# A two-layer graph network: reordered opening and x1 stage, work moved between GpSimd, ScalarE and VectorE, another closing

### Which function is being tuned?

```
x: 16 x 1024 x 256 (f32); adj: 16 x 1024 x 1024 (i32, zeros and ones, symmetric, ones on the diagonal)
# layer 0
e_k   = leaky(einsum('bid,bjd->bij', x * a_k, x), 0.2)     # one per edge kind
alpha = sigmoid(where(adj == k + 1, e_k, -max))
x1    = layernorm(x + einsum('bij,bjd->bid', alpha, x) + bias)
# layer 1, H = 4 heads of F = 64
Wh    = (x1 @ W).reshape(b, n, H, F)
e     = leaky(e_src[:, :, None, :] + e_dst[:, None, :, :], 0.2)
alpha = softmax(where(adj > 0, e, -1e9), axis=2)
out   = layernorm(x1 + elu(einsum('bijh,bjhf->bihf', alpha, Wh)))
```

### What does the change do?

In the opening (batch 0) VectorE builds the near edges of tiles 0 to 6 and the far edges of tiles 1 to 3 (before: near 0 to 3; the rest on ScalarE); the leak of tile 1 stands ahead of the mask of tile 0, its banks are given back after the maximum alone, and ScalarE copies the low x ahead of the high part of tile 1. The squares of W are summed by a product with one column.

In the x1 stage of batch 1 the low part of tile 0 is made by VectorE from the unshifted alpha, without ScalarE's second pass and GpSimd's subtraction; the sum banks are freed by `free_sum` ahead of the leak and the mask; the old heads' Relu and sum with x1 are one VectorE operation per tile, in place of a ScalarE and four GpSimd operations. The late edges move behind the high part of tile 1, and the old heads' exponential from tile 2 to tile 3.

The high part of the next x is copied by ScalarE in two halves (heads 1 and 2, step 3), no longer by VectorE. In batch 1 the adjacency checks run in pairs. In the closing head 2 is divided inside ScalarE's Relu and exponential, tile by tile; statistics are split at 192 columns; the root is ScalarE's, the reciprocal VectorE's; the check of the sums reads the inverses; ScalarE issues the last store itself.

```
+BY_VECTOR = ((0,), (4, 5))
+    FAR_BY_VECTOR = 3
...
-                elif part == 3:
+                elif part == 3 and b == 0:
                     split_alpha(b, 0)
...
-                if half >= 3:
-                    cut = slice((half - 3) * RT * H // 4, (half - 2) * RT * H // 4)
-                    pool.wait_ge(relu_ready, b + 1)
-                    nc.gpsimd.tensor_tensor(out_heads[:, cut], heads[:, cut, 0:F], x1_heads[:, cut], ALU.add).then_inc(relu_added, 1)
-                    return
...
-                if later(b):
+                if later(b) and t == 0:
+                    nc.scalar.activation(high, own, ACT.Identity, bias=ones[:, 0:1]).then_inc(alpha_high, 1)
+                elif later(b):
...
+                elif part >= 2:
+                    cut = slice((part - 2) * RT // 2, (part - 1) * RT // 2)
+                    act.wait_ge(x_rows_in, b * 16 + 16)
+                    act.wait_ge(summed, b * RT)
+                    nc.scalar.activation(x_parts[:, 0, cut], x_rows[:, cut], ACT.Copy).then_inc(next_x_high, 1)
...
                 for t in range(2, RT):
-                    high_alpha(b, t - 1)
                     if b == 0 and t == 2:
                         copy_x_low(0)
                         copy_x_low(1)
+                    high_alpha(b, t - 1)
                     if later(b) and t == 2:
-                        for late in LATE_EDGES[1:]:
+                        for late in LATE_EDGES:
                             late_edge(b, late)
                     squash(b, t)
...
-                    if t == 2:
+                    if t == 3:
                         finish_last(0)
-                    elif t == 3:
-                        finish_last(1)
...
+                    if h in (1, 2) and t == 3:
+                        prepare_next(1 + h)
...
-                elif part == 1:
-                    act.drain()
-                    nc.scalar.activation(heads[:, :, 0:F], heads[:, :, 0:F], ACT.Relu).then_inc(relu_ready, 1)
...
-                for c in range(KT):
-                    last = nc.tensor.matmul(ps[:, 4, 0:D], ones[:], W_sq[:, c, 0:D], start=(c == 0), stop=(c == KT - 1))
+                for k in range(KT):
+                    for c in range(KT):
+                        last = nc.tensor.matmul(ps[:, 4, k:k + 1], W_sq[:, c, k * P:(k + 1) * P], ones[:, 0:1],
+                                                start=(c == 0 and k == 0), stop=(c == KT - 1 and k == KT - 1), skip_group_check=True)
...
+                elif b == 0 and t == 3:
+                    pe.wait_ge(first_banks_free, 1)
                 elif t >= 3:
                     pe.wait_ge(leaked, b * RT + t - 1)
...
-            def split_x(b):
-                dve.wait_ge(x_rows_in, b * 16 + 16)
-                nc.vector.tensor_copy(x_parts[:, 0], x_rows[:])
...
+            def build_far(t):
+                dve.wait_ge(far_adj_in[group_of(t)], 16)
+                nc.vector.tensor_scalar(edge[:, t, HN:N], adj_cols[:, t, HN:N], 1.0, None, ALU.is_equal).then_inc(far_built, 1)
...
                 last = nc.vector.tensor_tensor(own, own, score_banks(t)[:, 0:width], ALU.max)
+                if b == 0 and t == 1:
+                    last.then_inc(first_banks_free, 1)
...
+            def low_first(b):
+                dve.wait_ge(alpha_high, b * RT + 1)
+                nc.vector.scalar_tensor_tensor(alpha_parts[:, 0, 1, :], alpha[:, 0, :], 1.0, alpha_parts[:, 0, 0, :], ALU.add, ALU.subtract
+                                               ).then_inc(first_low, 1)
...
-                def take_sum(t):
-                    add_last(t)
+                def free_sum(t):
                     if t == 0:
                         dve.wait_ge(x_rows_in, b * 16 + 16)
                     dve.wait_ge(summed, b * RT + t + 1)
                     nc.vector.scalar_tensor_tensor(x1_rows[:, t, :], ps[:, 6 + t % 2, 0:D], 0.5, x_rows[:, t, :],
                                                    ALU.mult, ALU.add).then_inc(sum_taken, 1)
+                def take_sum(t):
+                    if b == 0 or t == RT - 1:
+                        free_sum(t)
+                    add_last(t)
+                    if t + 1 < RT:
+                        finish_last(("relu", t + 1))
                     dve.drain()
...
+                if b == 0:
+                    build_far(1)
+                    leak(b, 1)
                 mask_own(b, 0)
                 if b == 0:
-                    leak(b, 1)
                     mask_turned(0)
...
+                    if s >= 3 and later(b):
+                        free_sum(s - 3)
+                    if b == 0 and s + 1 <= FAR_BY_VECTOR:
+                        build_far(s + 1)
                     if s + 1 < RT:
                         leak(b, s + 1)
-                    if s < RT and (s > 1 or later(b)):
+                    if s < RT:
                         mask_own(b, s)
...
+                elif stage == "relu":
+                    if t == 0:
+                        dve.wait_ge(divided, b + 1)
+                    nc.vector.scalar_tensor_tensor(out_heads[:, cut], heads[:, cut, 0:F], 0.0, x1_heads[:, cut], ALU.max, ALU.add)
                 elif stage == "add":
-                    if t % (RT // 4) == 0:
-                        dve.wait_ge(relu_added, b * 4 + 1 + t // (RT // 4))
...
+            def take_roots(half):
+                cut = slice(half * RT // 2, (half + 1) * RT // 2)
+                act.wait_ge(closing_var, half + 1)
+                nc.scalar.activation(root1[:, cut], moments1[:, cut, 1], ACT.Sqrt, bias=eps[:, 0:1]).then_inc(closing_root, 1)
...
+            def close():
+                nc.scalar.activation(root1[:, 0:1], eps[:, 0:1], ACT.Sqrt)
+                act.drain()
+                take_roots(0)
+                normalise_closing(0, range(1, RT // 4))
+                take_roots(1)
+                normalise_closing(0, range(RT // 4, RT // 2))
+                normalise_closing(1, range(3 * RT // 4, RT))
+                act.drain()
+                act.dma_start(out[B - 1].rearrange("(t p) d -> p t d", p=P)[:, 3 * RT // 4:RT, :], x_rows[:, 3 * RT // 4:RT, :]
+                              ).then_inc(stored, 16)
...
+            def invert_roots(half):
+                cut = slice(half * RT // 2, (half + 1) * RT // 2)
+                dve.wait_ge(closing_root, half + 1)
+                nc.vector.reciprocal(rstd1[:, cut], root1[:, cut])
+                dve.drain()
+                nc.vector.scalar_tensor_tensor(shift1[:, cut], moments1[:, cut, 0], -1.0, rstd1[:, cut], ALU.mult, ALU.mult
+                                               ).then_inc(closing_shift, 1)
```

More of the change, by code:

```diff
@@ L75, in fast_path @@
     CHECK_AT = [RT, RT + 1, RT + 1 + H, RT + 1 + 2 * H]
-    CHECK_AT += [CHECK_AT[-1] + n for n in range(1, 7)]
+    CHECK_AT += [CHECK_AT[-1] + n for n in range(1, 8)]
     CHECKS = CHECK_AT[-1]
@@ L357, in later, with late_edges_of, late_until, early_until @@
             return b >= 1
+        def late_edges_of(b):
+            return LATE_EDGES if later(b) else LATE_EDGES[-1:]
+        def late_until(b):
+            return sum(len(late_edges_of(done)) for done in range(b))
+        def early_until(b):
+            return b * RT - late_until(b)
+        def low_made(b, t):
+            return b * (RT - 1) + min(b, 1) + t + (0 if later(b) else 1)
         def nothing(*_):
@@ L433, in store_closing @@
             def store_closing():
-                for t0 in range(0, RT, CLOSING_STEP):
+                for t0, by_vector, by_act in ((0, 1, 1), (RT // 4, 1, 3), (RT // 2, 3, 3)):
                     cut = slice(t0, t0 + CLOSING_STEP)
[L436 to L440, removed]
+                    sp.wait_ge(closing_low_ready, by_vector)
+                    sp.wait_ge(closing_high_ready, by_act)
                     sp.dma_start(out[B - 1].rearrange("(t p) d -> p t d", p=P)[:, cut, :], x_rows[:, cut, :]).then_inc(stored, 16)
@@ L556, in add_relu @@
                                         ).then_inc(closing_added, 1)
[L559 to L565, removed]
             def divide(b, h):
@@ L630, in squash @@
                 act.wait_ge(scored, b * RT + t + 1)
-                if t >= 2:
-                    act.wait_ge(alpha_ready, b * RT + t - 1)
+                if t == 2 and later(b):
+                    act.wait_ge(first_low, b)
+                elif t >= 2:
+                    act.wait_ge(alpha_ready, low_made(b, t - 2))
                 elif later(b):
@@ L725, in main @@
                         copy_x_low(1)
+                    high_alpha(b, t - 1)
                     if later(b) and t == 2:
-                        for late in LATE_EDGES[1:]:
+                        for late in LATE_EDGES:
                             late_edge(b, late)
                     squash(b, t)
-                    if b == 0 and t in (2, 3):
-                        for far in range(2, 5) if t == 2 else range(5, RT):
+                    if b == 0 and t in (3, 4):
```

(69 more changed lines are left out.)

114 lines of the change are left out of this document (54 added, 60 removed).

### What does the profiler show before the change?

One profiled execution on the slowest core, in us unless ns is written; L12 is line 12 of the kernel. 1 busy time (PEld: TensorE's weight loads), 2 busy tenths in 40 slices (PEclk: granted clock), 3 DMA queues, 4 the chain that ended last, 5 costly groups with the idle time before them and its releaser, 6 DMA issues.

```text
span 240.4 us, 7307 instructions; the slowest of 8 cores (239.1 to 240.4 us)
## 1 busy us (share of the span) xinstructions
PE 204.1 (85%) x3006; PEld 177.7 (74%) x3006; DVE 197.9 (82%) x457; ACT 184.0 (77%) x280; POOL 62.0 (26%) x90
## 2 busy tenths in 40 slices
PE   8696989998989899979979869997999999799000
PEld 8253779996659799979857649886789999799000
DVE  1896689978699999999977599986599999989870
ACT  2779999795569998958899975977589999791130
POOL 2323356474000000000073785634000022220040
PEclk9997999999999999999999979999999999999855
DMA  6999204103992000003000000010200000000023
GB/s 141 297 305 315 85 1 131 47 4 97 329 292 74 3 3 3 3 3 90 5 0 3 0 0 3 0 61 30 87 5 1 3 3 5 0 4 5 0 77 106
DMA packets 7522, 15.76 MB, mean 66 GB/s; under 512 B 795, under 2 KB 3132, under 8 KB 7228
## 3 DMA queue, kind: packets, MB, share of 16 engines
q1 hardware_dynamic: 7340, 15.24, 20.5%
q10 hardware_dynamic: 144, 0.00, 0.0%
HBM read 13.15 MB, written 2.10 MB: 63 GB/s over the span
## 4 chain that ended last, share of the span: by engine, by line
PE 35%; DVE 18%; ACT 17%; issue 12%; DVEq 7%; ACTq 3%; DMA 3%; POOL 2%; POOLq 1%; SPq 0%
PE ps L1012 13%; PE ps L1123 9%; ACT alpha L815 6%; PE ps L1039 3%; DVE weights L1422 3%; PE ps L1127 3%; DMA x_cols<-in_xT_halves 3%; PE ps L972 2%; DVEq L1521 2%; ACT ps L639 1%; ACT alpha L638 1%; ACT edge L665 1%; PE ps L1026 1%; DVE alpha L1231 1%; ACTq L718 1%
## 5 line engine op out<-in xcount | busy, mean ns | idle before, releaser
L1123 PE MATMUL ps<-step_rhs,weights 128*128 128x130 f16 x1024 | 82.6, 219 | 3.8 <-DVE weights L1422 3.6
L1123 PEld LDWEIGHTS ps<-step_rhs,weights 128*128 128x128 f16 x1024 | 63.6, 97 | 5.0 <-DVE weights L1422 2.4
L815 ACT ACTIVATE alpha<-weights,dst_steep 128x1024 bf16<-128x1024 f32 x58 | 62.7, 1138 | 5.9 <-DVE weights L1422 5.1
L1127 PE MATMUL ps<-edge_rhs,edge 128*128 128x65 f16 x768 | 67.1, 193 | 0.0
L1127 PEld LDWEIGHTS ps<-edge_rhs,edge 128*128 128x128 f16 x768 | 58.9, 97 | 0.0
L1012 PE MATMUL ps<-x_parts,weights 128*128 128x256 f16 x384 | 46.1, 279 | 2.5 <-DVE x_rows L1308 2.5
L1012 PEld LDWEIGHTS ps<-x_parts,weights 128*128 128x128 f16 x384 | 37.9, 100 | 7.6 <-issue 2.8
L510 POOL TENSOR_TENSOR values<-alpha,values 128x896 f16<-128x896 f32 (+7 forms) x15 | 19.0, 1268 | 84.4 <-ACT alpha L653 70.8
L1422 DVE TENSOR_TENSOR weights<-alpha,edge 128x1024 f16<-128x1024 bf16 x58 | 39.6, 708 | 0.6 <-ACT alpha L815 0.6
L716 ACT ACTIVATE step_rhs<-adj_cols,minus_one 128x1024 f16<-128x1024 int32 x15 | 17.1, 1140 | 0.4
L1243 DVE TENSOR_TENSOR weights<-values,edge 128x2048 f16<-128x2048 f16 (+7 forms) x16 | 12.9, 807 | 3.2 <-POOL values L510 2.1
(11 more groups left out here) (190 smaller groups left out, 384.9 us busy)
## 6 DMA issues: line engine op xcount, KB each, us to landing
adj_cols<-in_adjT SPq DMA_DIRECT2D x9, 512.0 KB, 9.7
adj_cols<-in_adjT_halves SPq DMA_DIRECT2D x6, 512.0 KB, 12.3
x_cols<-in_xT_halves SPq DMA_DIRECT2D x4, 512.0 KB, 5.1
x_rows<-in_x_tiles SPq DMA_DIRECT2D x2, 1024.0 KB, 11.3
out<-prod_leak SPq DMA_DIRECT2D x2, 512.0 KB, 3.3
out<-x_rows SPq DMA_DIRECT2D x4, 256.0 KB, 2.6
adj_cols<-in_adjT_halves SPq DMA_DIRECT2D x2, 256.0 KB, 10.7
W_ext<-in_W SPq DMA_DIRECT2D x1, 256.0 KB, 13.4
```

What stands on the lines that cost most here:

```text
L815: nc.scalar.activation(above[:, k % RING, :], src_all[:, h, :], ACT.Relu, bias=dst_steep[:, t, h:h + 1], scale=STEEP).then_inc(above_ready, 1)
L1123: last = nc.tensor.matmul(bank[:, at:at + 2 * F1], step[:, n % STEPS, own], step_rhs[:, part, j, h, :], start=(h >= 1 and i % 3 == 0 and j ...
L1127: last = nc.tensor.matmul(bank[:, at + F1:at + 2 * F1], edge[:, j, own], edge_rhs[:, part, j, h, :], start=False, stop=(j == RT - 1 and pa ...
```

### What were the times without the change?

| what | before |
| --- | --- |
| median of 3 runs | 242.66 us |
| profiled execution: time, span | 242.2 us, 240.4 us |
| TensorE matmul busy | 204.1 us (85%) |
| VectorE busy | 197.9 us (82%) |
| ScalarE busy | 184.0 us (77%) |
| GpSimd busy | 62.0 us (26%) |
| chain that ended last: TensorE, VectorE, ScalarE, issue | 35%, 18%, 17%, 12% |

### Faster or slower?

The kernel now needs 0.65% more time.

The changed kernel takes 244.31 us (median of 7 runs, 243.62 to 245.3) against 242.66 us (median of 7, 242.3 to 243.07): ratio 1.0065, 95% interval 1.0048 to 1.0082. It is 0.65% slower; 236.5 us was forecast.

What follows compares the result with a forecast made beforehand. The prediction took a chain between engines, not one full engine, as the bound. Gains of 1.5 + 0.5 + 3 + 1.2 = 6.2 us gave 236.5 us, range 233.3 to 240.3.

Steps and rivals of the forecast that it cites:

- the sum: Total of the forecast gains over the whole kernel: 1.5 + 0.5 + 3 + 1.2 = 6.2 us, so 236.5 us.
- The opening: Batch 0's start: leaking tile 1 first, freeing banks earlier and moving edges into VectorE's idle time wins 1.5 us.
- The smaller norm product: Product that sums the squares of W, made smaller: another 0.5 us won.
- The x1 stage of batch 1: Second batch's x1 stage: sums taken first, Relu folded into VectorE, one ScalarE pass dropped; net 3 us won.
- The wait of 1.96 us: TensorE's idle time in the second batch's x1 stage, blamed on ScalarE's Relu feeding GpSimd feeding VectorE; counted as fully won.
- the add-up of 4.45 us: TensorE's 24 matmuls after its idle time in batch 1; about half the excess over 2.78 us, 0.8 us, won.
- the dropped ScalarE pass: Second ScalarE pass on tile 0 in the second batch's x1 stage, removed: another 1 us won.
- VectorE's eight new operations: Eight additions of about 0.4 us in the second batch's x1 stage fill VectorE; 0.8 us taken back.
- The closing: Kernel's end: ScalarE's root and VectorE's reciprocal replace GpSimd's root, check leaves the chain, statistics shrink; about 1.2 us won.
- The two copies of the next x: ScalarE copies, about 1 us each, in batch 0; VectorE loses the same work; counted as zero.
- The strongest way to the other side: VectorE limits the whole x1 stage and both copies delay the steps: 244 us; chance of any slower result 0.06.

### Why was the prediction wrong?

**The main cause was not in the sum at all.** The change also moves GpSimd's two subtractions that form the low part of the next x, 2.1 to 2.2 us each, from ahead of the last two layer-norm roots of batch 0 to behind the last one. There the first of them starts 0.07 us before VectorE's last normalisation, which then takes 2.20 us instead of 0.41 us; TensorE waits 1.89 us for it, and on four of the eight cores its granted clock falls to about 0.6 for the next 4 us, which costs those cores another 1.6 us (10.85 instead of 9.27 us from the first to the last value matmul). The slowest core sets the time. With the subtractions put back alone, the changed kernel took 241.16 us instead of 244.31 us; with that move alone made in the kernel before, 244.9 us instead of 242.63 us. So the move is worth about 2 to 3 us, and without it the change would have been 0.7% faster. This is why the change is slower and not faster; the other 4.7 us between 241.16 us and the 236.5 us forecast lie in the terms below. The prediction read the diff by VectorE, ScalarE and TensorE and did not mention GpSimd's order, although a VectorE operation of 16 elements that took 2.04 us, starting 0.12 us behind one of these subtractions, stood in the trace of before.

Making the subtractions wait for the normalisation gave 242.38 us: the normalisation was free again, and another VectorE operation took 2.20 us instead of 0.73 us. So it is the overlap with this GpSimd work that costs, and not VectorE's load. The Trainium skill, page "SBUF — State Buffer", section "Who interferes with whom", says that VectorE and GpSimd share one pair of SBUF ports as an exclusive lock: a VectorE instruction in a two-port mode, or with two SBUF inputs against a GpSimd instruction that reads SBUF, waits in full when GpSimd has started first. The trace agrees in the order of starts and in the length: the normalisation ended 0.15 us after the first subtraction did (61.69 against 61.54 us), and a split that reads one input from PSUM ran at 0.42 us beside the second. The 0.15 us is less than the 0.41 us that the normalisation takes free, so that it did nothing at all until then is not shown. That the ports are what is held is the page's word; the runs show the overlap and its length.

**The opening, forecast to win 1.5 us, lost 0.7 us** (first score to last sum, 48.2 us before, 48.9 us after). Two steps were wrong. VectorE's idle time was taken to hold the edges moved to it, and one far edge was counted where the diff has three. The scores of tile 3 did come earlier, but by 0.5 us (13.6 instead of 14.1 us after the first score): the leak of tile 1, though put ahead of the mask, began 0.2 us later than before, because the first six near edges ahead of it take 3.05 us. One of them takes 1.38 us instead of 0.41 us behind a GpSimd operation that began 0.19 us before it, and the second and third far edge take 1.18 and 1.09 us instead of 0.43 us, both begun while GpSimd works: the same collision again. For the near edge alone that is, as an estimate from the two durations, 1 us ahead of the leak; no run was made without it. And the edges left to ScalarE stand at tiles 3 and 4, where ScalarE is on the chain, not at tiles 2 and 3, where it idles 2.80 us: with the four far edges one tile earlier, on top of the subtractions put back, the kernel took 240.34 us instead of 241.16 us.

**The smaller norm product, forecast to give 0.5 us,** met its number by luck, once GpSimd was out of the way (7.65 us instead of 8.2 us from the last sum to the last value matmul). TensorE's product itself takes 0.95 us instead of 1.03 us, and the seventh sum lies as far ahead of the eighth, with the product between them, as before (4.9 us). What went is the wait of 0.55 us behind the held operation of 16 elements. VectorE's maximum over the product takes 0.14 us instead of 0.41 us, and with the subtractions put back that operation begins 0.13 us ahead of GpSimd's subtraction, where it began 0.12 us behind it before; it takes 0.18 us instead of 2.04 us.

**The x1 stage of batch 1, forecast to win 3 us net,** had a term wrong, and a part of its mechanism. The wait of 1.96 us went, the add-up of 4.45 us went back to 2.78 us, the dropped ScalarE pass gave its 1 us (the first sum comes 0.95 us earlier after the first score), and the sums ended 3.6 us earlier on the mean (42.7 instead of 46.3 us). But the stage to its last value matmul won only 1.5 us on the mean, and 2.0 us on the four cores that had been slowest. The mis-sized term is what VectorE's eight new operations take back, put at 0.8 us: with the subtractions put back the kernel took 239.14 us without them instead of 241.16 us with them, so they take 2.0 us. VectorE was full up to the end of the stage, where it takes the last sum 1.6 us after TensorE has it ready.

Two readings behind these terms were also off. The wait of 1.96 us was put down to GpSimd feeding VectorE; but VectorE was busy until then with a mask that took 1.69 us beside one of GpSimd's sums, and takes 0.82 us now that those GpSimd sums are gone. So about 0.9 us of the wait, an estimate from the two durations, was the same collision; what the new order of the sums is worth by itself was not told apart. And the slow add-up was not on every core: after the same wait of 1.96 us the granted clock of cores 0 to 3 fell to 0.50 to 0.54 over 142 to 144 us and their 24 matmuls took 4.1 to 4.45 us, while cores 4 to 7 stayed at 1.00 and took 2.78 us. These had 1.0 us less to win (54.7 against 55.7 us for the stage before).

**The closing, forecast to win 1.2 us,** lost 0.2 us (11.75 to 11.94 us from the last step to the core's last instruction). ScalarE's root takes 0.30 us for GpSimd's 1.02 us, and from the taking of the last head on the closing did win 1.0 us (11.0 to 10.0 us). The prediction left out what stands ahead: ScalarE's sixteen operations on head 2 last nearly 4 us where one exponential took 0.64 us, they make VectorE's statistics late, and the last head is taken 1.91 us after the last matmul instead of 0.75 us. With head 2 divided whole, on top of the subtractions put back, the kernel took 240.32 us instead of 241.16 us.

**The two copies of the next x, counted at nothing,** did cost nothing: batch 0's steps took 37.7 us instead of 38.0 us.

**The strongest way to the other side** named 244 us, which is near the measured time, by VectorE's full x1 stage and the copies. The number was met by another mechanism, which is luck: with all of VectorE's new work in place and only GpSimd's order restored, the kernel is faster than before.

### What carries over to other kernels?

When a diff moves work on an engine that is off the path, list what the others will run beside it, and search the trace of before for an instruction that lasts far longer than its size asks: here 2.04 us for 16 elements showed what GpSimd's long operation does to VectorE, and it cost TensorE only 0.55 us until it met the last link of a chain. Compare starts on two cores only when they are counted from a common event. Idle time of an engine can only be filled at the tile where it idles; the same four edges cost 0.8 us one tile later. And an engine that stops being waited for in the middle of a stage may still own its end: price added work there near its full issue distance (eight operations that start about 0.34 us apart cost 2.0 us).

### What did the runs show of the hardware?

The same idle time of TensorE did not cost the same clock. After a wait of 1.89 us on each of the eight cores, core 4 ran from 62 to 66 us at 0.58 of the clock and core 0 at 1.00. Four of eight cores fell with the whole change, one of eight with the move alone, and in the kernel before four of eight after the wait of 1.96 us in batch 1. So such a wait added a spread between cores, and the slowest core's time takes it: the spans went from 239.1 to 240.4 us before to 239.9 to 242.6 us after.

A VectorE operation that begins behind a long GpSimd operation shows in these traces as a longer busy time and not as a wait: 2.20 us instead of 0.41 us for a normalisation of 128x256, 1.69 us instead of 0.82 us for a mask of 128x1280, 1.38 us instead of 0.41 us for an edge of 128x512, 2.04 us instead of 0.18 us for 16 elements.

One ScalarE operation on 128x512 took 0.64 us, eight on 128x64, the same number of elements, 2.0 us, about 0.25 us each.
